# Graph kernel on eight cores: another queue for Wq, fewer warm-ups, three output rows on GpSimd, a new order

## The diff under test

Wq's first half goes out as the first transfer on ScalarE's queue and no longer as the second on SyncE's; WARM_UPS goes from 12 to 9; the sorting of the biases on TensorE moves behind the second half of the first projection; GpSimd makes the last normalisation of rows 4, 5 and 6, and VectorE keeps rows 0, 1, 2, 3 and 7; all lists of places are new. The order of the stores is as before. The lists of the second layer norm and the code:

```diff
-WARM_UPS = 12
+WARM_UPS = 9
...
-ACT_ELU = (133, 135, 140, 143, 148, 151, 153, 154)
+ACT_ELU = (133, 134, 141, 144, 147, 150, 152, 153)
...
-DVE_ADD = (166, 167, 171, 176, 181, 187, 190, 193)
-DVE_DEVIATION2 = (169, 172, 180, 183, 186, 191, 192, 194)
-DVE_NORMAL2 = (174, 177, 184, 188, 189, 195, 196, 197)
-POOL_PLACES = 46
+DVE_ADD = (166, 171, 176, 178, 181, 185, 189, 191)
+DVE_DEVIATION2 = (168, 175, 180, 183, 184, 188, 190, 192)
+DVE_NORMAL2 = (182, 187, 193, 194, -1, -1, -1, 195)
+POOL_PLACES = 49
...
-POOL_POWER2 = (38, 39, 40, 41, 42, 43, 44, 45)
+POOL_POWER2 = (38, 39, 40, 41, 42, 44, 46, 48)
+POOL_NORMAL2 = (-1, -1, -1, -1, 43, 45, 47, -1)
...
             def store(b, t):
-                sp.wait_ge(out_done, b * NT + t + 1)
+                r = b * NT + t
+                by_vector = sum(place >= 0 for place in DVE_NORMAL2[:r + 1])
+                if DVE_NORMAL2[r] >= 0:
+                    sp.wait_ge(out_done, by_vector)
+                else:
+                    sp.wait_ge(pool_out_done, r + 1 - by_vector)
                 sp.dma_start(out[b, t * P:(t + 1) * P, :], y2[b][t]).then_inc(d_out[b], 16)
...
             sp.dma_start(xT_in[0][:, 0, :], xT[0, 0:P, :]).then_inc(d_xT[0][0], 16)
-            sp.dma_start(wq[:, :, 0:P], Wq.rearrange(by_feature, p=P)[:, :, 0:P]).then_inc(d_wq[0], 16)
             sp.dma_start(wk[:, :, 0:P], Wk.rearrange(by_feature, p=P)[:, :, 0:P]).then_inc(d_wk[0], 16)
...
+            def normalise2(r):
+
+                if r is None:
+                    return
+                b, t = divmod(r, NT)
+                pool.wait_ge(rstd2_done, r + 1)
+                pool.wait_ge(mv2_done, r + 1)
+                pool.tensor_scalar(y2[b][t], y2[b][t], mv2[:, r, 0:1], rstd2[:, r:r + 1], ALU.subtract, ALU.mult
+                                   ).then_inc(pool_out_done, 1)
...
                         if c == FT - 1:
                             mm.then_inc(qk_ready, 1)
-                    if c == 0:
-                        sort_bias()
+                            if i == 0:
+                                sort_bias()
...
+            act.dma_start(wq[:, :, 0:P], Wq.rearrange("(c p) n -> p c n", p=P)[:, :, 0:P]).then_inc(d_wq[0], 16)
             act.dma_start(bias_in[:, 0, :], bq).then_inc(d_bias, 16)
             act.dma_start(bias_in[:, 1, :], bk).then_inc(d_bias, 16)
```

More of the change, by code:

```diff
@@ L80 @@
-DVE_INVERT_GRAPH = (148, 153, 156, 159, 173, 179, 182, 185)
-DVE_ADD = (166, 167, 171, 176, 181, 187, 190, 193)
-DVE_DEVIATION2 = (169, 172, 180, 183, 186, 191, 192, 194)
-DVE_NORMAL2 = (174, 177, 184, 188, 189, 195, 196, 197)
-POOL_PLACES = 46
[L85 to L88, removed]
-POOL_POWER2 = (38, 39, 40, 41, 42, 43, 44, 45)
+PE_SCORES = (1, 5, 10, 16, 23, 30, 36, 43, 52, 58, 66, 72, 79, 86, 93, 101)
@@ new lines @@
+PE_TURN = (3, 4, 6, 8, 9, 11, 12, 14, 15, 19, 20, 21, 22, 25, 26, 28, 29, 32, 33, 34, 37, 38, 39, 42, 44, 45, 48, 49,
+           50, 54, 55, 61, 62, 63, 64, 65, 68, 69, 70, 75, 77, 78, 80, 82, 84, 85, 88, 90, 91, 95, 96, 97, 98, 99,
+           104, 105, 107, 108, 109, 111, 112, 113, 117, 118)
+PE_WEIGH = (17, 31, 51, 67, 92, 100, 114, 121)
+PE_WEIGH_REST = (24, 35, 57, 71, 94, 102, 115, 122)
+PE_SCALES = (18, 41, 53, 73, 87, 103, 116, 120)
+PE_OUT = (47, 56, 76, 81, 110, 119, 125, 126)
+PE_QK = (-1, -1, 0, 2, 40, 46, 59, 60)
@@ new lines @@
+PE_V = (7, 13, 74, 83)
+PE_FOLD = (27, 89)
+PE_F2 = (106, 130)
+PE_TURN_GRAPH = (123, 124, 128, 131, 133, 135, 137, 139)
+PE_SUM = (127, 129, 132, 134, 136, 138, 140, 141)
+ACT_PLACES = 154
+ACT_EXP = (1, 2, 3, 5, 7, 8, 10, 11, 13, 15, 17, 19, 20, 23, 25, 26, 27, 31, 33, 34, 36, 37, 38, 40, 43, 47, 48, 50,
+           51, 52, 53, 57, 58, 59, 60, 62, 66, 67, 68, 69, 70, 72, 73, 75, 78, 79, 80, 81, 83, 84, 86, 89, 92, 94,
+           95, 96, 102, 103, 104, 105, 112, 114, 117, 119)
+ACT_TAKE = (4, -1, 6, -1, 9, 12, 14, 16, 18, 22, -1, 24, -1, 28, 29, -1, 32, -1, 39, -1, 41, 42, 44, -1, 49, -1, 54,
+            55, -1, -1, 61, 64, 65, -1, -1, -1, 71, -1, 74, 77, -1, -1, 82, 85, 87, 88, 91, 97, 98, 99, 100, 101,
+            106, 107, 109, 110, -1, 113, -1, 118, -1, -1, 122, 123)
@@ new lines @@
+ACT_QK = (-1, 0, 45, 63)
+ACT_SCALES = (21, 46, 56, 76, 90, 108, 121, 125)
+ACT_FOLD = (30, 93)
+ACT_BO = (35,)
+ACT_F2 = (111,)
+ACT_EXP_GRAPH = (124, 126, 129, 131, 138, 140, 145, 148)
+ACT_TAKE_GRAPH = (128, 130, 132, 137, 142, 146, 149, 151)
+ACT_ELU = (133, 134, 141, 144, 147, 150, 152, 153)
+ACT_LEAKY = (115, 116, 120, 127, 135, 136, 139, 143)
+DVE_PLACES = 196
+DVE_MAX = (1, 2, 3, 4, 8, 9, 10, 11, 15, 16, 17, 18, 21, 22, 23, 25, 28, 29, 30, 31, 34, 36, 37, 38, 41, 42, 43, 45,
+           47, 48, 51, 54, 58, 59, 60, 61, 67, 69, 73, 75, 79, 80, 81, 82, 85, 86, 89, 91, 97, 98, 100, 103, 107,
+           108, 109, 110, 115, 118, 119, 120, 125, 127, 129, 131)
@@ new lines @@
+DVE_MASK = (0, 5)
+DVE_TAKE = (-1, 7, -1, 13, -1, -1, -1, -1, -1, -1, 26, -1, 27, -1, -1, 32, -1, 39, -1, 40, -1, -1, -1, 46, -1, 50,
+            -1, -1, 57, 64, -1, -1, -1, 76, 77, 78, -1, 83, -1, -1, 93, 95, -1, -1, -1, -1, -1, -1, -1, -1, -1, -1,
+            -1, -1, -1, -1, 130, -1, 132, -1, 138, 139, -1, -1)
+DVE_QK = (-1, 6, 52, 74)
+DVE_V = (12, 19, 90, 105)
+DVE_INVERT = (14, 20, 24, 35, 55, 56, 63, 65, 70, 87, 92, 102, 112, 126, 137, 140)
+DVE_NORMALISE = (33, 49, 71, 88, 117, 128, 143, 150)
@@ new lines @@
+DVE_RESIDUAL = (53, 62, 94, 99, 133, 145, 153, 158)
+DVE_STATISTICS = (66, 72, 101, 113, 134, 146, 155, 160)
+DVE_DEVIATION = (68, 96, 104, 114, 136, 147, 157, 162)
+DVE_NORMAL = (84, 106, 116, 121, 142, 149, 161, 164)
+DVE_COLUMNS = (111, 122, 123, 124, 148, 151, 163, 165)
+DVE_BO = (44,)
+DVE_SCORE_GRAPH = (135, 141, 144, 152, 169, 170, 173, 177)
+DVE_INVERT_GRAPH = (154, 156, 159, 167, 172, 174, 179, 186)
+DVE_ADD = (166, 171, 176, 178, 181, 185, 189, 191)
+DVE_DEVIATION2 = (168, 175, 180, 183, 184, 188, 190, 192)
@@ L90 @@
+DVE_NORMAL2 = (182, 187, 193, 194, -1, -1, -1, 195)
+POOL_PLACES = 49
+POOL_MASK = (0, 3, 9, 13, 19, 24)
+POOL_MASK_GRAPH = (2, 6, 7, 10, 20, 25, 34, 37)
+POOL_WIDEN = (1, 4, 5, 8, 11, 12, 15, 16, 17, 18, 21, 23, 28, 30, 31, 32)
+POOL_POWER = (14, 22, 26, 27, 29, 33, 35, 36)
+POOL_POWER2 = (38, 39, 40, 41, 42, 44, 46, 48)
+POOL_NORMAL2 = (-1, -1, -1, -1, 43, 45, 47, -1)
 PE_KEEP_WARM = {130: 3}
-DVE_COPIES = (0, 6, 10, 17, 19, 20, 23, 24, 25, 27, 28, 31, 34, 35, 49, 53, 54, 57, 58, 62)
+DVE_COPIES = (1, 3, 10, 12, 15, 17, 19, 23, 25, 28, 29, 33, 34, 35, 37, 40, 41, 56, 58, 60, 61)
@@ L201, in build_program @@
         var1_done, x1_done, f_done = sem("var1_done"), sem("x1_done"), sem("f_done")
+        pool_out_done = sem("pool_out_done")
         leaky_done, gmax_done, grecip_done = sem("leaky_done"), sem("gmax_done"), sem("grecip_done")
@@ L375, in _ @@
                 power2(place_of(m, POOL_POWER2))
+                normalise2(place_of(m, POOL_NORMAL2))
         @block.tensor
```

## The program it belongs to

```python
q, k, v = x @ Wq + bq, x @ Wk + bk, x @ Wv + bv            # split into 8 heads
logits = where(adj > 0, q @ k.T / sqrt(32), -1e9)           # per batch and head
x = layernorm(x + relu((softmax(logits) @ v) @ Wo + bo))
h = x @ W.T
e = leaky_relu(h @ a1 + (h @ a2).T, 0.2)
e = where(adj == 0, -1e9, e)
x = layernorm(x + elu(softmax(e) @ x))
```

## The kernel as it stood

| what | value |
|---|---|
| time, median of 2 runs | 152.02 us (151.97 to 152.07) |
| the profiled execution: time, span of its slowest core | 151.54 us, 149.5 us (core 4) |
| span of the other cores | core 5 149.3 us; cores 0 to 3, 6 and 7 130.2 to 132.9 us |
| mean granted TensorE clock, share of full speed | core 4 0.822, core 5 0.826; the others 0.980 to 0.996 |
| core 4, busy: VectorE, ScalarE, GpSimd | 103.3 us (69%), 99.5 us (67%), 45.7 us (31%) |
| core 4, the chain that ended last | TensorE 94% of the span |

### Its profile

How to read it: one execution, slowest core, us unless ns; L and a number is a source line. 1 busy time by engine, 2 the same in 40 slices (tenths; PEclk the granted TensorE clock), 3 DMA queues, 4 the chain that set the end, 5 groups by cost and what they waited for, 6 DMA issues and landing times.

```text
span 149.5 us, 2960 instructions; the slowest of 8 cores (130.2 to 149.5 us)
## 1 busy us (share of the span) xinstructions
PE 142.2 (95%) x959; PEld 94.2 (63%) x959; DVE 103.3 (69%) x327; ACT 99.5 (67%) x240; POOL 45.7 (31%) x57
## 2 busy tenths in 40 slices
PE   7999999999999999999999999999999999989940
PEld 7732668647546465556648684666776687878820
DVE  0027868647747586657776989896886778797783
ACT  3025787797868588439569873988789345798430
POOL 3018970003900000700069970940023011211331
PEclk9999888888888888888888888888888888888885
DMA  3799980000000000000000000000000000011113
GB/s 99 184 315 354 256 289 27 2 7 0 0 0 4 0 0 0 0 0 4 2 0 4 0 0 0 2 0 7 0 2 0 4 0 0 0 35 37 40 65 105
DMA packets 6618, 6.90 MB, mean 46 GB/s; under 512 B 1067, under 2 KB 5068, under 8 KB 6604
## 3 DMA queue, kind: packets, MB, share of 16 engines
q1 hardware_dynamic: 6316, 6.72, 14.4%
q10 hardware_dynamic: 288, 0.00, 0.1%
HBM read 5.67 MB, written 1.05 MB: 45 GB/s over the span
## 4 chain that ended last, share of the span: by engine, by line
PE 94%; issue 1%; DVE 1%; POOL 1%; POOLq 0%; ACT 0%
PE ring L482 24%; PE score_bank L470 14%; PE o_bank L503 13%; PE ring L598 10%; PE ring L529 6%; PE ring L453 6%; PE ring L427 6%; PE ring L392 5%; PE o_bank L604 4%; PE ring L585 3%; PE ring L515 2%; POOL rstd L366 1%; PE ring L525 1%; PE ring L542 1%; PE score_bank L560 1%
## 5 line engine op out<-in xcount | busy, mean ns | idle before, releaser
L815 DVE CUSTOM_DVE_ANT_0 probs<-score_bank,mask_a 128x512 f32<-128x512 f32 x64 | 41.4, 685 | 14.4 <-PE score_bank L470 10.1
L642 ACT ACTIVATE probs<-probs,shift 128x512 f32<-128x512 f32 x64 | 45.8, 717 | 1.6 <-DVE shift L815 1.5
L482 PEld LDWEIGHTS ring<-ident,probs 128*128 128x128 f32 x256 | 33.8, 157 | 13.4 <-issue 9.1
L482 PE MATMUL ring<-ident,probs 128*128 128x128 f32 x256 | 39.6, 308 | 0.0
L653 ACT COPY pT<-ring 128x512 f32<-128x512 f32 x44 | 24.8, 581 | 14.3 <-PE ring L482 14.2
L470 PE MATMUL score_bank<-k_f,q_f 32*128 32x512 f32 x128 | 21.5, 744 | 0.0
L503 PE MATMUL o_bank<-pT,v 128*32 128x256 f32 x256 | 20.0, 440 | 0.0
L598 PE MATMUL ring<-rows,g_pT 128*128 128x256 f32 x64 | 18.1, 439 | 0.4 <-issue 0.4
L330 POOL COPY rden_wide<-rden 128x128 f32<-128x128 f32 x16 | 4.5, 293 | 42.0 <-DVE rden L833 41.8
L826 DVE COPY pT<-ring 128x512 f32<-128x512 f32 x20 | 13.5, 685 | 3.8 <-PE ring L482 3.5
L352 POOL TENSOR_SCALAR mask_g<-adj_in 128x512 bf16<-128x512 int32 x8 | 15.7, 1959 | 0.6
(11 more groups left out here) (92 smaller groups left out, 172.0 us busy)
## 6 DMA issues: line engine op xcount, KB each, us to landing
adj_in<-in_adj SPq DMA_DIRECT2D x8, 256.0 KB, 7.4
xT_in<-in_xT SPq DMA_DIRECT2D x4, 256.0 KB, 6.3
rows<-in_x SPq DMA_DIRECT2D x2, 512.0 KB, 8.1
out_x<-g_p SPq DMA_DIRECT2D x4, 128.0 KB, 1.7
out_x<-adj_in SPq DMA_DIRECT2D x4, 128.0 KB, 1.9
wq<-in_Wq SPq DMA_DIRECT2D x2, 128.0 KB, 5.3
wk<-in_Wk SPq DMA_DIRECT2D x2, 128.0 KB, 4.6
wv<-in_Wv SPq DMA_DIRECT2D x1, 256.0 KB, 7.5
```

Source lines behind the costliest of these rows:

```text
L482: mm = pe.transpose(bank[:, t * P:(t + 1) * P], probs[n % PROB_BUFS][:, t * P:(t + 1) * P], ident[:])
L642: act.activation(masked, masked, ACT.Exp, scale=-1.0, bias=shift[:, n:n + 1], accum_out=den[:, u, j:j + 1]).then_inc(exp_done, 1)
L815: dve.tensor_tensor_reduce(probs[n % PROB_BUFS][:], score_bank[j][:], mask_a[b][:, t, :], -SCALE, BIG, ALU.add, ALU.min, shift[:, n:n + 1] ...
```

## A guess before measuring

The prediction took TensorE to bound the kernel, busy for 142.2 of 149.5 us. Its sum was 152.02 - 1.3 (start) + 1.45 (stores) - 0.2 (order) = about 152.0 us, range 149.8 to 153.7.

## Measured

New time over old: 0.8808, so faster.

The changed kernel took 152.76 us as the median of 13 executions (133.91 to 153.38); the kernel before, beside it, 152.20 us (151.88 to 152.83, 10 executions). The ratio formed from these is 0.8808 (0.8786 to 0.883), but it sets those executions of the changed kernel in which all eight cores were near TensorE's full clock (four of the 15 with known clocks, 133.9 to 134.3 us) against ten of the kernel before of which none was that quick; in its profiled execution two cores were granted only 0.82. So 0.88 is not the worth of the change. The other eleven executions of the changed kernel, each with two to six cores at 0.81, took 152.1 to 153.4 us, median 152.8: 0.6 us (0.4%) above the kernel before.

A forecast was written before the change was run, and what follows sets the result against it.

The forecast's parts named there:

- the queue of stores: At the kernel's end, stores of rows 2 to 7 wait for row 2; row 7's store starts 1.45 us later.
- the gain at the start: Before the first projection, three fewer warm-ups save 1.3 us, with the inputs there at about 5 us.
- The last chain: Last row's work after TensorE's end, until 147.2 us: not shortened; GpSimd's row 6 normalisation, 1.0 us, ends before row 7's power.
- The order: Between start and end, the new order leaves TensorE the same work: -0.2 us, with 1.5 either way.
- long stretch: TensorE's work from the first score matmul to its end, where the new order was put at -0.2 us.

## Review

### Why the prediction was right and wrong

The prediction said that the kernel would stay within 2%, at 152.0 us, since 1.3 us gained at the start and 1.45 us lost at the end nearly cancel. The measured median was 152.76 us, within its range of 149.8 to 153.7; run beside the kernel before with all cores near full clock, the change is slower by 0.5% (0.05 to 1.0%), 1.1 us of a core's span. The cancelling that was forecast did not take place: almost nothing came from the start, the end cost more, and that the total came within 1 us is in part luck.

The sum also took the granted clock as given: it starts from 152.02 us, the time with two cores at 0.82, and has no term for an execution without such a core. Four of the changed kernel's 15 had none and took 133.9 to 134.3 us, and the ratio of 0.88 comes from them. With 0.81 or 0.82 on the slowest core either kernel takes about 152 us, near full clock 132 to 137 us on the chips used here. Why the low clock came in some executions and not in others is open.

**The main cause of the outcome is the queue of stores, and it was named.** The prediction: rows 2 and 3 are normalised late, SyncE stores in the order of the rows, so rows 2 to 7 all leave at the end, 1.45 us later. The mechanism is shown both ways: holding the stores back in the old kernel lengthened the tail of a core, from VectorE's end to the span's, from 2.6 to 4.6 us and its span by 2.1 us; letting rows 4, 5 and 6 go ahead of rows 2 and 3 in the changed kernel shortened the tail from 4.4 to 2.9 us (the two measured on different chips) and brought the kernel level with the old one (ratio 1.0012, 0.9983 to 1.0041, on one chip). The size was too small: 1.5 to 2.0 us instead of 1.45. The issues were counted rightly (an issue was called 0.43 us and summed at 0.45; it took 0.45 to 0.46): the last store started 1.5 us after VectorE's end on seven of the eight cores, where it had followed at once. What was put at nothing is the landing: with six stores of 128 KB in a row the last one took a median of 2.7 us from issue to landing in the old kernel with its stores held back, against 2.1 us in the old kernel. On core 6 of the held-back kernel the six took 1.69, 1.79, 2.15, 2.46, 2.78 and 2.83 us, each longer than the one before it; whether they wait for each other or for the stores of other cores was not tried.

**The step that failed is the gain at the start.** The prediction: three warm-ups fewer are 1.3 us, since the inputs are there at about 5 us. TensorE did begin the projection 0.4 to 1.3 us earlier, but its first scores came only 0.2 and 0.3 us earlier on the two pairs of cores compared (core 4 before with core 2 after, core 6 with core 6). The new start alone, in the old kernel, was worth 0.4 us in a core's span and nothing certain in the time (ratio 0.997, 0.9919 to 1.0021), and nine warm-ups alone brought no gain (1.0055).

Two things took the gain away. The first, on the cores that were last, is a wait for inputs: with the new start alone in the old kernel one core waited 2.31 us for Wk's first half and 0.99 us for xT's second half, and its first scores came at 12.54 us, where with the old start no core of that chip was later than 12.00 us. The prediction had added up what the queues had moved by 5 us on one core (670 KB) and taken it for the 512 KB that are needed, but part of that belonged to transfers issued behind them. In the profile of the old kernel xT's first half had landed by 4.2 us on every core, but Wq's first half landed at 4.1 to 5.4 us, Wk's at 5.2 to 6.7 us, and xT's second half, wanted 1.7 us after the projection's begin, at 6.5 to 7.9 us.

The second is TensorE's own pace. The first eight matmuls of the projection on core 6, in the old kernel and in the changed one:

```profile
6.13 1.10 PE L392 MATMUL ring<-xT_in,wq 128*32 128x512 f32 x8
```

```profile
5.19 1.83 PE L409 MATMUL ring<-xT_in,wq 128*32 128x512 f32 x8
```

They begin 0.94 us earlier and take 0.73 us longer, with no wait for an input in the rows, and 0.21 us is left, which is what the first scores gained. The warm-ups before them follow each other every 0.21 us; in the old kernel the last ones on this core came every 0.11 to 0.13 us, in the changed one the projection took over before that. The granted clock reads 1.00 in both stretches, so the pace is seen in the matmuls alone. The eight took 1.39 to 1.94 us on six cores of the changed kernel, and 1.26 to 1.43 us on three cores of the old one. So in the old kernel the last three warm-ups, whose number is fixed and does not follow the inputs, covered a wait on some cores and slow matmuls on others; how the loss in the time of the slowest core divides between the two was not tried.

Moving Wq to another queue did not, on the whole, make it land earlier. The Trainium skill, page "DMA: Bandwidth & Descriptors", section "Issuing engines are not separate DMA queues", says that transfers from different engines run on the same 16 DMA engines, and that issuing from several saves only the time of issue. The trace agrees: on the slowest core of the changed kernel Wq, issued at 0.79 us, took 4.79 us and landed at 5.58 us, and TensorE waited 0.46 us for it; issued at 1.24 us in the old kernel it had landed at 5.15 us on its slowest core. Over the eight cores the median landing was at 4.7 us in either kernel, though the issue was 0.45 us earlier.

**The last chain wasn't quite untouched.** The prediction held that GpSimd's normalisation of row 6 takes 1.0 us and ends before row 7's power is wanted. It took 1.22 to 1.39 us and ended too late on all eight cores: row 7's power started 0.28 to 0.54 us after its variance was there, and not 0.08 us as in the old kernel. On seven cores TensorE's end to VectorE's end grew by 0.14 us for it; core 6 of the changed kernel shows the worst case:

```profile
124.97 1.39 POOL L381 TENSOR_SCALAR adj_in<-adj_in,mv,rstd 128x256 f32<-128x256 f32 x1
...
125.63 0.15 DVE L968 TENSOR_SCALAR var<-mv 128x1 f32<-128x1 f32 x1
...
126.33 0.58 POOL L372 TENSOR_TENSOR rstd<-var,minus_half 128x1 f32<-128x1 f32 x1
126.95 0.41 DVE L975 TENSOR_SCALAR adj_in<-adj_in,mv,rstd 128x256 f32<-128x256 f32 x1 [0.45 <-POOL rstd L372]
```

Row 7's variance is there at 125.78, the power starts at 126.33, and VectorE waits 0.45 us; here the chain took 4.02 us instead of 3.71, on the other cores at full clock 3.85. The estimate of 1.0 us halved the time of a GpSimd mask over twice the columns; another operation with other types is no measure. The page "GPSIMD Engine Reference" of the Trainium skill, section "Engine selection", says of elementwise work on GpSimd that "1-input is roughly line-rate"; here the same normalisation took 0.41 us on VectorE and 1.2 to 1.4 us on GpSimd, and the measurement decides.

**The order** was put at -0.2 us, within 1.5, and stayed within that. From the first scores to TensorE's end core 6 took 112.04 us before and 111.98 after, at full clock. At a clock of 0.81 the stretch fell from 131.8 and 131.9 us on the two such cores before to 131.2 us on both after, and TensorE's idle time in it from 0.4 to 0.0 us on the cores compared; these are one execution of each kernel.

The terms as measured at full clock: start 0 to -0.4, long stretch -0.1, last chain +0.1 to +0.3, stores +1.5 to +2.0; a sum of 1.1 to 2.2 us, against 1.1 us (all executions side by side) and 1.5 us (core 6 of the two profiles) measured in the span. On the slow-clocked cores that set the time of 152 us they were -0.3, -0.7, +0.1 and +1.9: 1.0 us in the span.

### What to carry to other kernels

When work is handed to another engine, follow also the order in which its results are sent off: one late row at the head of an in-order queue of stores holds back all rows that were ready, and the end of a kernel has nothing left to hide it. Before warm-ups are cut, look for the landing of every input of the first block on several cores, not for the first one on one core, and whether the last warm-ups already run at full pace; the slowest core sets the time. And compare granted clocks before ratios: here executions of one and the same kernel differed by 14% with them, and the change made half a per cent.

### What the runs showed of the hardware

- Issuing a store of 128 KB took SyncE 0.33 to 0.35 us where stores stood apart and about 0.45 us each from the third of a row on. With six in a row the span ended 4.2 to 4.8 us after VectorE's end in the old kernel with its stores held back (3.8 to 4.8 us in the changed one), against 2.3 to 2.9 us.
- TensorE's first eight projection matmuls (128x512 fp32) took 1.09 to 1.94 us, as much as that apart on the cores of one execution, without a wait for an input. Where the last warm-ups already came every 0.11 us and not every 0.21 us it was 1.09 or 1.10 us. The granted clock read 1.00 at either pace.
- Inputs issued at the same place of the program land at very different times on the eight cores of one execution: with the new start alone in the old kernel, the wait for Wk's first half was 2.31 us on core 1, 0.36 us on core 4.
- GpSimd took three times VectorE's time for a 128x256 fp32 subtract and multiply with a scalar for each partition: 1.22 to 1.43 us against 0.41 us.
- The granted clock of 0.81 came and went by pairs of neighbouring cores (0 and 1, 2 and 3, and so on), from none to three pairs in one execution of the changed kernel; cores of the other pairs in the same execution stayed at 0.97 to 0.99.
